# A new front for a graph layer with experts: the norm in four pieces, weights split by ScalarE and VectorE, one sort matmul per column

### What does this kernel compute?

```python
xn = _layernorm(x, axis=-1)
h_rel = jnp.einsum('ni,roi->rno', xn, W_rel)          # 8 types
msg = h_rel[edge_type, src]
seg = edge_type * N + dst
agg = jax.ops.segment_sum(msg, seg, num_segments=R * N).reshape(R, N, d_out)
cnt = jnp.maximum(count of edges per (type, dst), 1.0)
gnn = xn @ W_self.T + jnp.sum(agg / cnt, axis=0) + bias
x = x + gnn + linear_attention(xn) @ w_out + b_out
x = x + mixture_of_experts(_layernorm(x))             # top 2 of 8
```

### Which lines change?

- x is loaded in four pieces, the first tile first, and the norm runs on pieces of 1, 2, 4 and 3 tiles. Transposes run three tiles ahead of the table tiles.
- The type weights are no longer scaled before the table matmuls: ScalarE rounds them, VectorE takes the rest, type 0 in two halves. The scale goes into ScalarE's copies of each tile, and its inverse into the matmul that takes off the float16 part. GpSimd has no part in it.
- In the sort the row's one-hot carries the source as a signed float16 between 1 and 2, the step's one-hot the destination as a power of two in bfloat16; one matmul per column takes the place of two. ScalarE makes two step one-hots of six (Square, then Relu), VectorE four, and VectorE's six row one-hots are one instruction each.
- The type of a step comes from the bucket counts. The two biases are added by a matmul with two rows of ones in the last matmuls of the attention part, not by GpSimd.
- VectorE's loops over buckets and columns are unrolled.

The diff, cut to its core:

```diff
-    ACT_COLS = 4
-    STEPS_IN = STEPS + 2
+    ACT_COLS = 2
     HT = R * NT
     RAW = 4
     H_BANKS = 3
-    OFF_AT = NT + NT // 2
+    OFF_AT = NT + 5
     ROWS_AT = 2 * NT + 5
+    AHEAD_T = 3
+    W_AT = 4
...
-    CONSTS = 30
-    ACT_COUNTS = NB // 2
-    ACT_EARLY = 13
+    CONSTS = 28
+    ACT_COUNTS = 20
+    SRC_SIGN = 1024
...
+        LN_GROUPS = [range(0, 1), range(1, 3), range(3, 7), range(7, NT)]
         HALVES = [range(0, NT // 2), range(NT // 2, NT)]
+        def root_of(rnd):
...
-            sp.dma_start(src_i[:, 0:EJ], src[0:EJ * P].rearrange("(p j) -> p j", p=P)).then_inc(edges_in, 16)
+            def load_x(h):
+                t0, t1 = LN_GROUPS[h][0], min(LN_GROUPS[h][-1] + 1, NT - 1)
+                sp.dma_start(x2[:, t0:t1, :], x[t0 * P:t1 * P, :].rearrange("(t p) d -> p t d", p=P)).then_inc(x_in[h], 16)
+            load_x(0)
...
-            load_type(0)
-            for h, (t0, t1) in enumerate(((0, NT // 2), (NT // 2, NT - 1))):
-                sp.dma_start(x2[:, t0:t1, :], x[t0 * P:t1 * P, :].rearrange("(t p) d -> p t d", p=P)).then_inc(x_in[h], 16)
+            for t_sb, t_dram, t_in in ((dst_i, dst, edges_in), (typ_i, etype, edges_in), (src_i, src, src_in)):
+                sp.dma_start(t_sb[0:ETAIL, EJ:EC], t_dram[EJ * P:E].rearrange("(p j) -> p j", j=1)).then_inc(t_in, 16)
+            load_x(2)
+            load_x(3)
...
-            def split_type(r):
-                raw = wrel_raw[r % RAW]
-                if r >= 2:
-                    pool.wait_ge(h_done, (r - 1) * NT)
-                pool.wait_ge(scale_ready, r + 1)
-                g.tensor_scalar(raw[:], raw[:], w_scale[:, r:r + 1], None, ALU.mult).then_inc(wrel_scaled, 1)
-                pool.wait_ge(wrel_scaled, r + 1)
-                g.tensor_scalar(wrel_hi[r % 2][:], raw[:], 1.0, 0.0, ALU.mult, ALU.add).then_inc(wrel_rounded, 1)
-                pool.wait_ge(wrel_rounded, r + 1)
-                g.tensor_tensor(wrel_lo[r % RAW][:], raw[:], wrel_hi[r % 2][:].bitcast(F32), ALU.subtract).then_inc(wrel_ready, 1)
-            split_type(0)
-            split_type(1)
-            pool.wait_ge(bias_ready, 1)
-            pool.wait_ge(xn_ready, NT)
-            for t in range(NT):
-                g.tensor_tensor(x2[:, t, :], x2[:, t, :], bias_row[:, 0, :], ALU.add).then_inc(x_biased, 1)
+            pool.wait_ge(h_done, NT)
             pool.dma_start(x_slots.rearrange("(t p) d -> p t d", p=P),
...
+            def round_type(r, ks):
+                if r == 1:
+                    act.wait_ge(wrel_ready, 2)
+                    act.wait_ge(squared, 1)
+                s.copy(wrel_hi[r % 2][:, ks, :], raw_of(r)[:, ks, :]).then_inc(wrel_rounded, 1)
...
-            square(0)
-            act.wait_ge(bkt_ready, 1)
-            act.wait_ge(half_ready, 1)
-            count_less(1, ACT_EARLY)
-            half_root(act, 0, 0)
-            count_less(ACT_EARLY + 1, ACT_COUNTS)
-            half_root(act, 0, 1)
-            for t in range(NT):
+            def round_rows_of(t):
                 act.wait_ge(tr_done, t + 1)
                 s.copy(xnT_hi[:, :, t * P:(t + 1) * P],
                        bank[t % 2].rearrange("p (k m) -> p k m", k=KD)).then_inc(tr_rounded, 1)
-            for r in range(1, RAW):
-                square(r)
...
+            act.dma_start(wrel_raw0[:, 0:KD // 2, :], w_rel_t[0, 0:KD // 2 * P].rearrange("(k p) o -> p k o", p=P)).then_inc(wrel_half_in, 16)
+            act.dma_start(wrel_raw0[:, KD // 2:KD, :], w_rel_t[0, KD // 2 * P:D].rearrange("(k p) o -> p k o", p=P)).then_inc(wrel_in[0], 16)
+            act.wait_ge(consts, 1)
+            s.activation(root_junk[:], ones[:, 0:1], ACT.Sqrt)
+            half_root(act, 0, 0)
+            act.wait_ge(wrel_half_in, 16)
+            round_type(0, slice(0, KD // 2))
+            half_root(act, 0, 1)
+            act.wait_ge(wrel_in[0], 16)
+            round_type(0, slice(KD // 2, KD))
+            for t in range(AHEAD_T):
+                round_rows_of(t)
+            square(0)
+            half_root(act, 0, 2)
...
-                s.copy(stage[:, n % 4, D:2 * D], h_bank(n)[:]).then_inc(h_copied, 1)
+                s.activation(stage[:, n % 4, D:2 * D], h_bank(n)[:], ACT.Copy, scale=w_scale[:, n // NT:n // NT + 1]).then_inc(h_copied, 1)
...
-                for c in range(min(ACT_COLS, EC - batch * COLS)):
+                at_least(act, step_hot_ready, batch * ACT_COLS)
+                cs = range(min(ACT_COLS, EC - batch * COLS))
+                for c in cs:
                     j = batch * COLS + c
-                    s.activation(oh_step[:, j % SORT, :], iota_h[:], ACT.Sign, scale=-1.0, bias=step_f[:, j:j + 1]
-                                 ).then_inc(step_fn_ready, 1)
+                    s.activation(step_dist[:, c, :], iota_h[:], ACT.Square, bias=nstep_f[:, j:j + 1]).then_inc(step_dist_ready, 1)
+                for c in cs:
+                    j = batch * COLS + c
+                    act.wait_ge(step_dist_ready, batch * ACT_COLS + c + 1)
+                    s.activation(oh_step[:, j % SORT, :], step_dist[:, c, :], ACT.Relu, scale=ndst_w[:, j:j + 1], bias=dst_w[:, j:j + 1]
+                                 ).then_inc(step_hot_ready, 1)
             batches = 0
             for n in range(HT):
-                if n % NT == NT // 2 and 1 <= n // NT <= R - RAW:
-                    square(n // NT + RAW - 1)
+                r, t = divmod(n, NT)
+                if n == 2:
+                    half_root(act, 0, 3)
+                if t == W_AT - 1 and r + 1 < R:
+                    square(r + 1)
+                if t == W_AT and r + 1 < R:
+                    round_type(r + 1, slice(0, KD))
+                if n < ACT_COUNTS // 2:
+                    if n == 0:
+                        act.wait_ge(bkt_ready, 1)
+                        act.wait_ge(half_ready, 1)
+                    count_less(2 * n + 1, 2 * n + 2)
                 while batches * COLS < columns_after(n).stop and batches * COLS < EC:
                     step_functions(batches)
                     batches += 1
                 act.wait_ge(h_done, n + 1)
+                if t == 0:
+                    act.wait_ge(scale_ready, r + 1)
                 at_least(act, h_stored[n % 4], 16 * (n // 4))
-                s.copy(stage[:, n % 4, 0:D], h_bank(n)[:]).then_inc(hi_copied, 1)
+                s.activation(stage[:, n % 4, 0:D], h_bank(n)[:], ACT.Copy, scale=w_scale[:, r:r + 1]).then_inc(hi_copied, 1)
                 if n > 0:
                     copy_rest(n - 1)
+                if n + AHEAD_T < NT:
+                    round_rows_of(n + AHEAD_T)
...
-                mm(h_bank(n)[:], ident_h[:], stage[:, n % 4, 0:D], start=False, stop=True, skip_group_check=True
+                mm(h_bank(n)[:], minus_inv[:, n // NT % 2, :], stage[:, n % 4, 0:D], start=False, stop=True, skip_group_check=True
...
-                    pe.wait_ge(step_fn_ready, batch * ACT_COLS + min(ACT_COLS, EC - batch * COLS))
-                step = oh_step[:, j % SORT, :]
-                mm(bank[5][:, 0:STEPS_IN], row_src[batch % 2][:, :, c], step, start=(j == 0), stop=(j == EC - 1), skip_group_check=True)
-                mm(bank[6][:, 0:STEPS_IN], row_code[batch % 2][:, :, c], step, start=(j == 0), stop=(j == EC - 1),
+                    pe.wait_ge(step_hot_ready, batch * ACT_COLS + min(ACT_COLS, EC - batch * COLS))
+                mm(bank[5][:, 0:STEPS], row_src[:, j % SORT, :], oh_step[:, j % SORT, :], start=(j == 0), stop=(j == EC - 1),
                    skip_group_check=True).then_inc(oh_used, 1)
-            pe.wait_ge(consts, CONSTS)
-            sum_squares(0)
-            for t in range(NT):
+            def transpose_tile(t):
                 pe.wait_ge(xn_ready, t + 1)
                 at_least(pe, tr_copied, t - 1)
                 transpose_rows(t, t % 2)
+            pe.wait_ge(consts, 3)
+            for t in range(AHEAD_T):
+                transpose_tile(t)
+            pe.wait_ge(consts, CONSTS)
             for n in range(HT):
                 h_tile(n)
-                if n == 4:
-                    sum_squares(1, RAW - 1)
-                if n % NT == NT // 2 + 2 and 1 <= n // NT <= R - RAW:
-                    sum_squares(n // NT + RAW - 1)
+                if n == 0:
+                    sum_squares(0)
+                if n % NT == W_AT + 1 and n // NT + 1 < R:
+                    sum_squares(n // NT + 1)
+                if n + AHEAD_T < NT:
+                    transpose_tile(n + AHEAD_T)
...
-                                 k == 0, k == KD - 1)
+                                 k == 0, False)
                     if k == KD - 1:
-                        last.then_inc(mix_done, 1)
+                        pe.wait_ge(small_in, 16 * 4)
+                        mm(mix_bank(n)[:], ones[0:2, :], bias_rows[:], start=False, stop=True).then_inc(mix_done, 1)
...
+            def rest_of_type(r, ks, rounded):
+                dve.wait_ge(wrel_rounded, rounded)
```

(219 more changed lines are left out.)

118 lines of the change are left out of this document (53 added, 65 removed).

### What did one profiled run look like?

The page is one execution under the profiler, slowest core; times in us unless marked ns, Lnnn a source line. Parts: engine busy times, 40 slices in busy tenths (PEclk is TensorE's granted clock), DMA queues, the critical chain, the costliest instruction groups (busy, mean ns, idle before and its releaser), DMA issues.

```text
span 1342.0 us, 20444 instructions
## 1 busy us (share of the span) xinstructions
PE 1068.0 (80%) x4964; PEld 722.3 (54%) x4965; DVE 650.8 (48%) x1394; ACT 601.4 (45%) x1406; POOL 665.3 (50%) x462
## 2 busy tenths in 40 slices
PE   0799999939999687889989666450799998999980
PEld 0677777626666333344445333130677876787860
DVE  6719999997777301112334455762233322323324
ACT  7534443318888556578778888220111111111100
POOL 6086333210000377777777776275526199366006
PEclk9999999969999699999999999765799998999995
DMA  6038332200000777777777776603533473442107
GB/s 232 24 144 302 110 118 90 91 16 8 16 17 16 266 209 211 211 211 211 209 211 211 211 209 194 203 16 140 208 114 113 148 282 125 170 143 109 39 24 229
DMA packets 75406, 195.11 MB, mean 145 GB/s; under 512 B 9756, under 2 KB 10140, under 8 KB 75328
## 3 DMA queue, kind: packets, MB, share of 16 engines
q0 software_dynamic: 29984, 99.39, 24.9%
q1 hardware_dynamic: 37568, 80.60, 16.8%
q10 hardware_dynamic: 7776, 14.16, 3.0%
HBM read 151.31 MB, written 42.81 MB: 145 GB/s over the span
## 4 chain that ended last, share of the span: by engine, by line
PE 45%; DVE 16%; issue 12%; DMA 10%; ACT 9%; POOL 5%; POOLq 1%; DVEq 1%; SPq 0%
DMA work<-h_table,gidx 7%; DVE work L1221 6%; PE bank L805 5%; PE pair L805 4%; PE pair L807 4%; PE pair L806 4%; PE bank L807 4%; PE pair L926 4%; PE bank L806 4%; ACT work L669 4%; PE pair L927 3%; DVE slot_f L1228 3%; PE bank L850 3%; PE bank L851 2%; ACT work L695 2%
## 5 line engine op out<-in xcount | busy, mean ns | idle before, releaser
L582 POOL DMA_INDIRECT work<-h_table,gidx x313 | 296.8, 948 | 280.2 <-DVE gidx L1304 180.1
L926 PE MATMUL pair<-work 128*128 x392 | 155.6, 397 | 77.6 <-SPq L461 40.9
L693 ACT ACTIVATE dist<-iota_f,ndst 128x128 f32<-128x128 f32 x392 | 153.4, 391 | 23.3 <-PE pair L928 16.3
L695 ACT ACTIVATE work<-dist,ones 128x128 f16<-128x128 f32 x392 | 157.4, 402 | 12.7
L776 ACT ACTIVATE hT_hi<-bank 128x512 fp32r<-128x512 f32 x54 | 32.4, 600 | 272.9 <-PE bank L1068 272.9
L927 PE MATMUL pair<-work 128*128 x392 | 154.6, 394 | 0.0
L595 POOL TENSOR_TENSOR weights<-w_raw,weights 128x4096 fp32r<-128x4096 f32 x16 | 144.0, 8997 | 1.3
L1315 DVE TENSOR_SCALAR count_f<-pair,w_scale 128x1 f32<-128x1 f32 x80 | 17.5, 219 | 252.5 <-PE pair L928 252.4
L926 PEld LDWEIGHTS pair<-work 128*128 128x128 f16 x392 | 38.4, 98 | 178.7 <-issue 172.1
L669 ACT ACTIVATE work<-iota_h,typ_i 128x394 f16<-128x394 f16 x209 | 111.1, 612 | 40.2 <-PE bank L851 23.2
L592 POOL TENSOR_SCALAR weights<-w_raw 128x4096 fp32r<-128x4096 f32 x16 | 58.4, 3648 | 142.1 <-DMA w_raw<-in_w 111.2
(11 more groups left out here) (265 smaller groups left out, 2243.7 us busy)
## 6 DMA issues: line engine op xcount, KB each, us to landing
w_raw<-in_w SPq DMA_DIRECT2D x16, 2048.0 KB, 11.3
h_table<-stage SPq DMA_DIRECT2D x80, 256.0 KB, 2.0
wrel_raw<-in_w_rel_t SPq DMA_DIRECT2D x8, 1024.0 KB, 7.9
x_slots<-work POOLq DMA_DIRECT2D x1, 6912.0 KB, 27.2
xs<-x_slots ACTq DMA_DIRECT2D x27, 256.0 KB, 3.0
y_slots<-y_sb ACTq DMA_DIRECT2D x27, 256.0 KB, 2.0
work<-h_table,gidx POOLq DMA_INDIRECT x313, 3.7
b_row<-in_b SPq DMA_DIRECT2D x8, 512.0 KB, 4.5
```

Of the source, the lines that this page charges most:

```text
L582: g.indirect_dma_start(msg[:, slot, :], None, h_table, bass.IndirectOffsetOnAxis(ap=gidx[:, t:t + 1], axis=0)).then_inc(gathered[slot], 16)
L693: s.activation(dist[:, t % 2, :], iota_f[:, 1:P + 1], ACT.Square, bias=ndst[:, t:t + 1]).then_inc(dist_ready, 1)
L695: s.activation(oh_dst[:, t % GRP, :], dist[:, t % 2, :], ACT.Relu, scale=-1.0, bias=ones[:, 0:1]).then_inc(ohd_ready, 1)
L926: mm(agg[:, one, :], hot, msg[:, bass.ds(slot, 1), 0:D], start=False, stop=False, skip_group_check=True)
```

### How long did it take before?

| | |
|---|---|
| median of three runs | 1343.16 us (1340.7 to 1343.17) |
| profiled execution, time / span | 1343.81 us / 1342.0 us |
| TensorE busy | 1068.0 us (80%) |
| VectorE busy | 650.8 us (48%) |
| ScalarE busy | 601.4 us (45%) |
| GpSimd busy | 665.3 us (50%) |
| L850, L851 (sort matmuls, 313 each) | 105.4 and 104.0 us |
| L669 (step functions of the sort, ScalarE, 209) | 111.1 us |
| L555, L557, L559 (scaling and splitting the type weights, GpSimd, 8 each) | 44.9, 16.8 and 38.4 us |
| L1221, L1228 (ranking, VectorE, 80 each) | 81.4 and 60.2 us |

### What was predicted before the run?

Up to about 440 us, TensorE's table and VectorE's sort were taken to bound the kernel, since later gathers follow the sort's end. Gains 60 (front) + 10 (sort) − 3 (bias matmuls) = 67 us gave 1276 us, range 1255 to 1300.

### Faster or slower?

New time over old: 0.9678, so faster.

The changed kernel takes 1298.93 us, the median of four runs (1298.88 to 1300.66), against 1342.76 us before, measured beside it: a ratio of 0.9678, with a 95% interval of 0.9663 to 0.9692. The profiled execution has a span of 1297.1 us, 44.9 us less than the 1342.0 us of before.

The account below looks back on a forecast made before the run.

Parts of the forecast that it names:

- the front: Stages up to the sort's start: the sort begins near 240 us instead of 299.50 us, 60 us won.
- the one for the sort: Sort stage: ScalarE's four passes pace six columns at 2.26 us; 133 us instead of 143 us, 10 us gained.
- The table's start: Front: first table matmul at about 16 us instead of 48.69 us, by loading x's first row tile first.
- The wait for VectorE's keys: End of the table, before the sort: at most a few microseconds, where it was 17.01 us before.
- The start of the sort: After 73 table tiles of 2.96 us (216 us) and some 8 us of starts and waits: near 240 us.
- The term of 8 us: Front: some 8 us allowed for starts and waits on top of 73 table tiles at 2.96 us each.
- The rival named for the other side: Sort: VectorE's two-scalar one-hots slow, 4 us for six columns, sort 212 us, kernel about 1353 us; chance of slower 0.03.
- The later stages: Gather stage: the bias matmuls fall into it, which waits mostly on gathers; 3 us lost.

### Why was the prediction right, and where it was short?

The forecast was 1276 us in a range of 1255 to 1300; measured were 1298.93 us, 1 us inside the range. The direction was right, and so was the place of most of the gain, the front; the gain was forecast 23 us too large, by two terms, and of these the one for the sort named the wrong engine.

**What made the kernel faster.** The front: VectorE's first sort one-hots come 47.0 us earlier (252.45 against 299.45 us), and from the first gather to the end nothing changed (889.2 us in both). Two parts carry this. The first table matmul comes 33.1 us earlier (15.56 against 48.69 us), and the end follows it: with VectorE's bucket keys put ahead of the norm again, and ScalarE's counts ahead of its first square root, that matmul came 12.4 us later, the first gather 11.4 us later and the kernel took 12.0 us longer. The second part is VectorE's ranking, which now ends with the table: TensorE waited 17.20 us for the first one-hots behind table tile 72 and now waits 2.37 us. The ranking keeps up in part because GpSimd no longer works beside it: with GpSimd's passes for types 2 to 7 put back alone, that wait was 10.4 us, the first gather came 9.4 us later, the kernel took 1310.79 us against 1299.82 us, and pairs of scans that take 1.62 us stretched to as much as 7.59 us. The ranking also begins earlier (85.05 against 111.63 us), and a pair of buckets, in a loop now unrolled, takes 2.90 us where it took 3.15 to 3.25 us undisturbed; what these two are worth was not tried. The Trainium skill, SBUF — State Buffer, section "Who interferes with whom", says that a VectorE instruction with two inputs in SBUF contends with a GpSimd instruction that reads SBUF. The trace agrees: the scan, which has two such inputs, stretched just while GpSimd's passes ran.

**The table's start: right.** The first table matmul was forecast at about 16 us and came at 15.56 us. The wait for VectorE's keys, forecast as at most a few microseconds, was right too, at 2.37 us.

**The start of the sort: 12 us late.** The forecast put 8 us for starts and waits on 73 tiles of 2.96 us, and so the sort at 240 us; it came at 252.45 us. The term of 8 us was too small: the 73 tiles took 237.2 us, 21 us over 73 times 2.96, where they had taken 235.9 us before. Taking the split off GpSimd freed them of two waits, 1.73 us at the second type and 6.98 us at the last, and new ones took their place. The forecast had no term for the zeroing of the slot buffer, a transfer of 6.9 MB that was issued at 94.95 us before and is now issued at 52.69 us. One table store then took 15.33 us, where the median of the stores is 2.0, and TensorE stood still for 5.5 to 6.0 us. With the zeroing in nine pieces this wait was gone, tile 72 ended 7.3 us earlier and the kernel took 1291.43 us against 1299.82 us beside it, 8.4 us less. Before the change the same transfer also ran among table stores, yet none took over 8.0 us and TensorE did not wait for one; why it costs more at its new place is not shown. The other excess over 3.00 us from tile to tile is read from the timeline and was not tried by itself: 3.5 us in the first two tiles, which wait for the next rows and whose first matmuls start 0.43 us apart, not 0.23, 2.8 us for transposes in the six tiles after them, and 3.1 us for sixteen small matmuls within one tile.

**The sort: the wrong engine.** The forecast let ScalarE set the pace, with 2.26 us for six columns, and came to 133 us with the copies. VectorE sets it: four step one-hots in 1.17 us and six row one-hots in 1.34 us, 2.50 us. 52 batches make 130 us, and VectorE's waits for TensorE in the table tiles, for which the forecast had no term, add 12.3 us; with the two ends it is the 145.05 us measured. When VectorE had to make one more one-hot of six, the way from the first one-hots to the first gather took 20.4 us more, and the kernel 20.1 us, although ScalarE had half the passes; this shows VectorE as the limit. The rival named for the other side, that VectorE's two-scalar one-hots are slow, came true in kind, at 2.50 us where it asked for 4.

So the new sort did not shorten its stage (142.45 us before, 145.05 us after), although one matmul per column took 36 us off TensorE's busy time there. The halving is not worth nothing: with each sort matmul issued twice the sort up to the first gather took 8.6 us longer and the kernel 10.1 us. What TensorE gave up, VectorE took on: before, it made the rows of six columns in three instructions of 768 elements and the steps in two of 394, 1.88 us together; now it issues ten smaller ones in 2.50 us.

**The later stages: 3 us too careful.** The forecast took 3 us off the gain for the bias matmuls among the gathers; they cost nothing that can be seen (889.2 us from the first gather to the end, before and after).

The two misses, 12.5 and 12.1 us, less these 3 us make 21.6 of the 23 us; the rest lies in rounded terms and in the difference between a profiled execution and a median.

### What carries over to other kernels?

When a change halves one engine's work in a stage, add up the other engines' work per unit of that stage by instruction count and not by elements alone: here VectorE's ten small instructions of 2.50 us replaced five of 1.88 us, and the stage became 2.6 us longer. When a stage moves forward, look for transfers that move with it: a store that mostly takes 2 us took 15 us beside a zeroing of 6.9 MB, and cutting that transfer in pieces gave 8.4 us. And before a ranking or scan on VectorE is made faster, see what GpSimd does beside it: putting its passes back cost 9.4 us up to the first gather.

### What did the runs show of the hardware?

- A one-hot of 128 elements took 0.223 us from start to start on VectorE (six in 1.34 us), and one of 392 elements 0.293 us (four in 1.17 us): three times the elements for 0.07 us more. Before the change a one-hot of 394 elements with one scalar column and a constant took 0.235 us (two in 0.47 us); the new form has two scalar columns and another output type, and which of the two makes the difference was not tried. The Trainium skill, VectorE: DVE Perf Modes, section "The TRN2 errata — SBUF-src ops pay a fixed extra latency per instruction", says that each instruction pays a fixed cost and that many small tiles pay it each time. The trace agrees in kind. The section's 58 cycles plus a quarter of the elements would be 0.094 us for 128 elements, and its measured fixed part of about 150 cycles would make it 0.190 us; both are estimates from that page, and the 0.223 us measured decides.
- TensorE's granted clock in the sort fell from 0.98 to 0.86 of full speed with the halved matmuls. Table matmuls that follow a stretch of waits there start 0.43 us apart at first, and 0.23 us apart later in the same tile. With each sort matmul issued twice the clock was 0.97 from 250 to 420 us, where the changed kernel had 0.82 in its first profile and 0.86 in the second. The rows are of the changed kernel's first table tile within the sort:

```profile
271.46 0.63 PE L831 MATMUL pair<-wrel_hi,xnT_lo 128*128 128x512 f32 x1
271.89 0.63 PE L832 MATMUL pair<-wrel_lo,xnT_hi 128*128 128x512 f32 x1
...
274.10 0.40 PE L832 MATMUL pair<-wrel_lo,xnT_hi 128*128 128x512 f32 x1
274.34 0.40 PE L830 MATMUL pair<-wrel_hi,xnT_hi 128*128 128x512 f32 x1
```

  These two levels are 1.2 and 2.4 GHz. VectorE waits for TensorE just at these tiles; what part of its 12.3 us the lower clock makes was not tried.
